# Attention and expert kernel: the prologue in another order, with pieces of query and key work between rows of the max pass

## The diff under test

Pieces 0, 1 and 2 are projected first, as soon as the first two token groups are turned; piece 3 and the values follow. Pieces 4 to 7 are projected between rows 1 to 4 of unit 0's max pass, and the late weights are turned behind row 5. ScalarE keeps the later pieces in a buffer of their own (`proj_rest`) and copies the late weights, which VectorE did; GpSimd splits and stores pieces 4 to 7, between its splits of the row maxima. The key and query biases are loaded as columns and not worked out with a product and a sum. ScalarE's queue loads the identity and the weights, GpSimd's the tables for the max pass, SyncE's the tokens; GpSimd's queue also loads the second head of unit 0, on which TensorE waits at row 4. The sum of tokens and output bias moves from the prologue to unit 4 of the loop.

```diff
@@ -34,6 +34,11 @@
 K_EXP = ROW_MAX + PARTS
 SLOTS = 4
 SAVED = (48, 16, 16, 48)
+FIRST = 4
+PIECE_BANK = (6, 0, 1, 5, 1, 2, 7, 0)
+V_BANK = (2, 7, 6, 0)
+TURN_BANK = (4, 5, 3, 4)
+W_BANK, LATE_BANK = 3, 1
 
 TC = 4
 CHUNKS = NT // TC
@@ -127,7 +132,7 @@
 
 def loads_by(m):
 
-    return sum(5 + (k % UNITS_C < SLOTS) for k in range(m % SLOTS, m + 1, SLOTS))
+    return sum(5 - 2 * (k == 0) + (k % UNITS_C < SLOTS) for k in range(m % SLOTS, m + 1, SLOTS))
...
         heads = sb("heads", [P, 2, 2, 2, QUARTER])
+        proj_rest = heads[:].rearrange("p b q k n -> p (b q) (k n)")
...
@@ -302,19 +310,17 @@
 
         @block.sync
         def _(sp):
-            sp.dma_start(w_nat[:], t["qkv_w"].rearrange("(a p) d -> p a d", p=P)).then_inc(ld_w, 16)
-            sp.dma_start(ident[:], t["c_ident"]).then_inc(ld_w, 16)
             for g in range(NT // 4):
                 s, blk = 4 * g // NB, 4 * g % NB
                 sp.dma_start(x_tok[:, 4 * g:4 * g + 4, :], t["x"][s, blk * P:(blk + 4) * P, :].rearrange(
                     "(a p) d -> p a d", p=P)).then_inc(ld_x[g], 16)
-                if g == 0:
-                    sp.dma_start(bias_all[:].rearrange("p h c d -> p (h c d)"),
-                                 t["qkv_b"].partition_broadcast(P)).then_inc(ld_bias, 16)
-            sp.dma_start(distance[:], t["c_distance"]).then_inc(ld_const, 16)
-            sp.dma_start(slope_eye[:, 0:4, :], t["c_slope_eye"][0:4].rearrange("h p n -> p h n")).then_inc(ld_const, 16)
-            sp.dma_start(k_stacks[ROW_MAX:K_EXP, :, :, :].rearrange("r k e n -> r (k e) n"),
-                         t["c_minus"].unsqueeze(1).broadcast_to([PARTS, 2 * SLOTS, N])).then_inc(ld_const, 16)
+                if g == 1:
+                    with nc.allow_non_contiguous_dma(reason="one value per partition"):
+                        for c in range(2):
+                            sp.dma_start(bias_qk[:, c:c + 1], t["qkv_b"].rearrange("(h c d) -> c h d", c=3, d=DH)[c]
+                                         .unsqueeze(2)).then_inc(ld_columns, 16)
+            sp.dma_start(bias_all[:].rearrange("p h c d -> p (h c d)"),
+                         t["qkv_b"].partition_broadcast(P)).then_inc(ld_bias, 16)
 
...
-            def load_parts(m):
+            def load_parts(m, mine=(0, 1)):
                 slot, s, half = m % SLOTS, m // (2 * UNITS_C), (m // UNITS_C) % 2
-                for e in range(2):
+                for e in mine:
...
                 save(y)
             for b in range(3):
                 sp.wait_ge(parts_saved[b], SAVED[b])
-            load_parts(0)
+            load_parts(0, (0,))
             load_parts(1)
-            for y in range(3, 8):
-                save(y)
+            save(3)
             load_parts(2)
-            sp.dma_start(slope_eye[:, 4:H, :], t["c_slope_eye"][4:H].rearrange("h p n -> p h n")).then_inc(ld_slopes, 16)
             load_max(0)
-            for b in range(4):
-                sp.wait_ge(parts_saved[b], 2 * SAVED[b])
...
@@ -396,6 +398,10 @@
                 if m + 3 < UNITS:
                     if m > 0:
                         sp.wait_ge(ring_full, EXP_PLACE[m - 1, NB - 1, 1] + 1)
+                    if m + 3 == UNITS_C:
+                        sp.wait_ge(parts_saved[3], SAVED[3])
+                    if m + 3 == PER_S * UNITS_C:
+                        sp.wait_ge(rest_saved, sum(SAVED))
                     load_tables(m + 3)
                     load_parts(m + 3)
...
         @block.gpsimd
         def _(pool):
+            pool.dma_start(distance[:], t["c_distance"]).then_inc(ld_const, 16)
+            pool.dma_start(slope_eye[:, 0:4, :], t["c_slope_eye"][0:4].rearrange("h p n -> p h n")).then_inc(ld_const, 16)
+            pool.dma_start(k_stacks[ROW_MAX:K_EXP, :, :, :].rearrange("r k e n -> r (k e) n"),
+                           t["c_minus"].unsqueeze(1).broadcast_to([PARTS, 2 * SLOTS, N])).then_inc(ld_const, 16)
             pool.dma_start(wo_nat[:], t["out_w"]).then_inc(late_w, 16)
             pool.dma_start(wq_nat[:], t["qkv_w2"].rearrange("(a p) d -> p a d", p=P)).then_inc(late_w, 16)
             pool.dma_start(wp_nat[:], t["proj_w"]).then_inc(late_w, 16)
-            pool.dma_start(out_b[:], t["out_b"].partition_broadcast(P)).then_inc(late_row, 16)
             pool.memset(v_unit[:], 0.0).then_inc(v_zeros, 1)
...
-            pool.wait_ge(late_row, 16)
-            pool.wait_ge(x_turned, NT // 4)
-            pool.tensor_tensor(x_tok[:], x_tok[:], out_b[:].unsqueeze(1).broadcast_to([P, NT, D]),
-                               ALU.add).then_inc(b_added, 1)
+            for b in range(3):
+                pool.wait_ge(parts_saved[b], SAVED[b])
+            h = head_of(0, 1)
+            pool.dma_start(k_stacks[0:PRODUCTS, 0, 1, :], k_dram[0, h].rearrange("d p n -> (d p) n").unsqueeze(
+                0).broadcast_to([PARTS, PARTS * DH, N])).then_inc(first_loaded, 16)
+            pool.dma_start(q_stacks[0:PRODUCTS, 0, HALF:N], q_dram[0, h, :, :, 0:HALF].rearrange(
+                "p d n -> (p d) n").unsqueeze(1).broadcast_to([PARTS * DH, PARTS, HALF])).then_inc(first_loaded, 16)
+
+            def split_rest(y):
+
+                s, c, half = piece(y)
+                k, b = y - FIRST, y % 4
+                cols = slice(half * 512, (half + 1) * 512)
+                pool.wait_ge(q1_ready, y + 1)
+                if k == 0:
+                    pool.wait_ge(q3_ready, FIRST)
+                pool.tensor_tensor(rest[:, y % 2, :], proj_rest[:, k, :], parts[:, b, 0, :],
+                                   ALU.subtract).then_inc(rest_left, 1)
+                pool.wait_ge(rest_left, k + 1)
+                pool.tensor_copy(parts[:, b, 1, :], rest[:, y % 2, :]).then_inc(rest_middle, 1)
+                pool.wait_ge(rest_middle, k + 1)
+                pool.tensor_tensor(parts[:, b, 2, :], rest[:, y % 2, :], parts[:, b, 1, :],
+                                   ALU.subtract).then_inc(rest_low, 1)
+                pool.wait_ge(rest_low, k + 1)
+                if c == 0:
+                    for i in range(PARTS):
+                        pool.dma_start(q_dram[s, :, i, :, cols], parts[:, b, i, :]).then_inc(rest_saved, 16)
+                else:
+                    pool.dma_start(k_dram[s, :, :, :, cols].rearrange("h d p n -> (h d) p n"),
+                                   parts[:, b, :, :]).then_inc(rest_saved, 16)
...
             def fetch(m):
 
+                if m < 2:
+                    split_rest(6 + m)
+                if m == 2:
+                    pool.dma_start(out_b[:], t["out_b"].partition_broadcast(P)).then_inc(late_row, 16)
+                if m == 4:
+                    pool.wait_ge(late_row, 16)
+                    pool.wait_ge(x_turned, NT // 4)
+                    pool.tensor_tensor(x_tok[:], x_tok[:], out_b[:].unsqueeze(1).broadcast_to([P, NT, D]),
+                                       ALU.add).then_inc(b_added, 1)
                 if m == 0:
...
-            pool.wait_ge(v_kept, NT // 4)
+            pool.wait_ge(v_kept, 2)
             copy_v(0)
             copy_v(1)
             copy_v(2)
+            pool.dma_start(slope_eye[:, 4:H, :], t["c_slope_eye"][4:H].rearrange("h p n -> p h n")).then_inc(ld_slopes, 16)
+            split_rest(4)
             split_max(0)
+            split_rest(5)
             split_max(1)
...
+            def turn_tokens(g):
+
+                pe.wait_ge(ld_x[g], 16)
+                for j in range(4):
+                    mm = pe.transpose(ps[:, TURN_BANK[g], j * P:(j + 1) * P], x_tok[:, 4 * g + j, :], ident[:])
+                mm.then_inc(x_turned, 1)
+
+            def project(y):
+
+                s, c, half = piece(y)
+                g = s * 2 + half
+                pe.matmul(ps[:, PIECE_BANK[y], :], w_t[:, c, :], x_t[:, g * 512:(g + 1) * 512],
+                          start=True, stop=True).then_inc(qk_ready, 1)
+
...
+            def project_v(g):
+
+                for j in range(4):
+                    tile = 4 * g + j
+                    mm = pe.matmul(ps[:, V_BANK[g], j * P:(j + 1) * P], x_t[:, tile * P:(tile + 1) * P], w_t[:, 2, :],
+                                   start=True, stop=True)
+                mm.then_inc(v_ready, 1)
...
+            turn_tokens(0)
+            turn_tokens(1)
             pe.wait_ge(w_kept, 3)
-            for y in range(8):
-                s, c, half = piece(y)
-                g = s * 2 + half
-                pe.wait_ge(x_kept[g // 2], g % 2 + 1)
-                if y >= 3:
-                    pe.wait_ge(qf_ready, y - 2)
-                pe.matmul(ps[:, 5 + y % 3, :], w_t[:, c, :], x_t[:, g * 512:(g + 1) * 512],
-                          start=True, stop=True).then_inc(qk_ready, 1)
-                if y % 2 == 1:
-                    gv = y // 2
-                    for j in range(4):
-                        tile = 4 * gv + j
-                        mm = pe.matmul(ps[:, 1 + gv, j * P:(j + 1) * P], x_t[:, tile * P:(tile + 1) * P],
```

(224 more changed lines are left out.)

## The computation

```python
qkv = x @ qkv_w.T + qkv_b
qkv = qkv.reshape(batch, seq_len, N_HEADS, 3 * D_HEAD).transpose(0, 2, 1, 3)
q, k, v = jnp.split(qkv, 3, axis=-1)
scale = jnp.sqrt(jnp.asarray(D_HEAD, dtype=x.dtype))
scores = jnp.einsum('bhid,bhjd->bhij', q, k) / scale
scores = scores + _alibi_bias(N_HEADS, seq_len, M_SLOPE, x.dtype)[None]
attn = jax.nn.softmax(scores, axis=-1)
out = jnp.einsum('bhij,bhjd->bhid', attn, v)
...
x = _layernorm(x + _L0_attn_ref(x, ...), axis=-1)
x = _layernorm(x + _L0_ffn_ref(x, ...), axis=-1)
```

## Baseline

| | us |
|---|---|
| median of 3 runs | 665.28 |
| lowest and highest | 664.58, 665.90 |
| the profiled execution's own time | 662.71 |
| its span in the profile | 660.9 |
| TensorE busy | 535.9 (81%) |
| VectorE busy | 406.1 (61%) |
| ScalarE busy | 342.6 (52%) |
| GpSimd busy | 194.9 (29%) |

### One profiled run, no edit

How to read it: one execution, slowest core, us unless ns; L and a number is a source line. 1 busy time by engine, 2 the same in 40 slices (tenths; PEclk the granted TensorE clock), 3 DMA queues, 4 the chain that set the end, 5 groups by cost and what they waited for, 6 DMA issues and landing times.

```text
span 660.9 us, 11452 instructions
## 1 busy us (share of the span) xinstructions
PE 535.9 (81%) x4355; PEld 286.7 (43%) x4355; DVE 406.1 (61%) x659; ACT 342.6 (52%) x662; POOL 194.9 (29%) x362
## 2 busy tenths in 40 slices
PE   4629999999999999989999999998932306999910
PEld 2302444444445454534455444453321204888710
DVE  1749877877797767798867799766053321222233
ACT  1710766766776867666766666676712111322303
POOL 4100331011125115114505004710406140445543
PEclk9955899999999999999999999998966556999965
DMA  6352123222322223222112122200100002433142
GB/s 151 95 160 56 48 62 106 83 84 80 112 88 67 95 74 109 62 82 70 51 45 60 53 75 65 65 24 2 34 16 32 0 13 65 129 109 103 56 135 64
DMA packets 49808, 47.61 MB, mean 72 GB/s; under 512 B 14442, under 2 KB 40020, under 8 KB 49755
## 3 DMA queue, kind: packets, MB, share of 16 engines
q1 hardware_dynamic: 45483, 36.97, 19.6%
q0 software_dynamic: 4272, 9.94, 4.4%
HBM read 31.86 MB, written 16.06 MB: 73 GB/s over the span
## 4 chain that ended last, share of the span: by engine, by line
PE 69%; DVE 15%; DMA 4%; ACT 3%; issue 3%; POOL 2%; SPq 2%; ACTq 0%; POOLq 0%; DVEq 0%
PE ps L669 32%; PE ps L707 16%; DVE row_max L1055 7%; PE ps L835 5%; PE ps L847 5%; PE ps L672 4%; PE ps L733 1%; DMA x_tok<-in_x 1%; DVE heads L1107 1%; DMA q_dram<-parts 1%; ACT probs L912 1%; PE ps L751 1%; PE ps L721 1%; DVE x_tok L1259 1%; DVE stats L1075 1%
## 5 line engine op out<-in xcount | busy, mean ns | idle before, releaser
L1055 DVE TENSOR_REDUCE row_max<-ps 128x1 f32<-128x1024 f32 x256 | 297.5, 1212 | 80.9 <-PE ps L672 42.0
L912 ACT ACTIVATE probs<-ps 128x512 f32<-128x512 f32 x512 | 268.0, 606 | 105.4 <-PE ps L672 66.1
L669 PE MATMUL ps<-k_stacks,q_stacks 96*128 96x512 bf16 x512 | 170.2, 399 | 24.1 <-DVE wv_t L1048 18.7
L669 PE MATMUL ps<-q_stacks,k_stacks 99*128 99x512 bf16 x512 | 164.6, 384 | 4.3 <-ACT probs L912 2.7
L707 PE MATMUL ps<-probs,v_unit 128*32 128x256 f32 x2048 | 124.4, 384 | 0.0
L672 PE MATMUL ps<-distance,slope_eye 128*128 128x128 bf16 x512 | 114.8, 224 | 0.0
L669 PEld LDWEIGHTS ps<-k_stacks,q_stacks 96*128 96x128 bf16 x512 | 44.6, 100 | 109.1 <-issue 43.4
L707 PEld LDWEIGHTS ps<-probs,v_unit 128*32 128x32 f32 x2048 | 60.3, 110 | 54.2 <-issue 10.8
L669 PEld LDWEIGHTS ps<-q_stacks,k_stacks 99*128 99x128 bf16 x512 | 48.9, 98 | 57.7 <-ACT probs L912 20.9
L672 PEld LDWEIGHTS ps<-distance,slope_eye 128*128 128x128 bf16 x512 | 50.7, 99 | 24.8 <-issue 1.4
L469 POOL COPY v_unit<-v_all 128x128 f32<-128x128 f32 x32 | 9.6, 303 | 163.0 <-PE ps L707 138.0
(11 more groups left out here) (162 smaller groups left out, 391.1 us busy)
## 6 DMA issues: line engine op xcount, KB each, us to landing
k_stacks<-k_dram SPq DMA_DIRECT2D x64, 144.0 KB
q_stacks<-q_dram SPq DMA_DIRECT2D x64, 72.0 KB
k_stacks<-in_c_alibi_k SPq DMA_DIRECT2D x32, 96.0 KB
w<-in_w SPq DMA_DIRECT2D x12, 256.0 KB, 3.0
xd<-blank POOLq DMA_DIRECT2D x8, 325.0 KB, 2.7
probs<-xd SPq DMA_DIRECT2D x8, 325.0 KB, 3.8
out_dram<-out_t SPq DMA_DIRECT2D x16, 128.0 KB
yt<-zeros POOLq DMA_DIRECT2D x4, 512.0 KB, 3.0
```

The costliest lines, as they stand in the source:

```text
L669: mm = pe.matmul(out, lhs, rhs, start=True, stop=not on_diagonal)
L912: act.activation(probs[:, k % KEPT, HALF * e:HALF * (e + 1)], ps[:, n % RING, :], ACT.Exp).then_inc(ring_read, 1)
L1055: dve.tensor_reduce(row_max[:, m % 2, i:i + 1], max_pair(k).rearrange("p a n -> p (a n)"), AX.X, ALU.max).then_inc(mx_used, 1)
```

## Measured

Change in run time: -2.7%.

The changed kernel took 647.66 us (median of four executions, 645.26 to 649.99), the kernel before 664.93 us (664.22 to 665.90) beside it: a ratio of 0.9734, 95% interval 0.9701 to 0.9766. The four executions lie in two pairs, 645.26 and 645.72, 649.61 and 649.99, so the median stands between two levels; the profiled execution is the fastest, 645.26 us with a span of 643.1 us.

What follows compares the result with a forecast made beforehand. A chain of transfers before the first row of the max pass, not an engine, was taken as the bound. Removing 18.8 us and adding 6 us gave 12.8 us less: 652.5 us predicted, range 646 to 658.

Steps and rivals of the forecast that it cites:

- What the change removed: Before the first row of the max pass: a chain of transfers, not an engine, bounds it; together 18.8 us go.
- The early start: At the projections' start: two token groups and the weight load leave the path; start near 8.5 us, 5.3 us earlier.
- The stretch from the third store to row 0: Before row 0: of 18.2 us, two issues and a landing remain, about 4.7 us, so 13.5 us go.
- the work added between the rows: Rows 1 to 5: four projections about 6.5 us, late transposes near 1, slack takes 1 to 2; 6 us come back.
- GpSimd as the way to a slower kernel: Pieces 4 to 7 ahead of row maxima: 24 us, near 676 us; spread, 1 or 2 at most; slower 0.04.

## Review

### Why the prediction was right, and which term was mis-sized

**What the change removed.** The prediction said that TensorE's first row of the max pass waits on a chain of transfers and not on an engine, and that the change takes most of it away. That was right and is the main cause: row 0 started at 45.28 us before and at 27.22 after, 18.06 us earlier, and from the main loop on the two kernels take the same time (595.8 and 595.7 us). The larger part of it is the condition that all eight pieces and the late weights be kept before row 0. With the later projections in front of row 0 and that condition put back, the kernel took 655.42 us; without it 645.83 us. Row 0 stood at 37.18 and 26.82 us. The condition costs 9.6 us because piece 7, the last, needs the buffer that the store of piece 3 has still to leave, and that store is issued behind the first stack loads. One step of the prediction was misread here: it said that the fifth piece (piece 4) waits for its buffer until 40.77 us. The fifth, sixth and seventh had their first parts made from 24.04, 25.80 and 27.56 us on; it was the eighth (piece 7) that waited, until 40.85. The transfer and its end were right, so the sum did not suffer.

**The early start.** The prediction put the first projection at 8.5 us and 5.3 us earlier; it came at 7.71, and the third store landed 6.4 us earlier (20.70 instead of 27.06). Two things carry it together. With all four token groups turned first, row 0 came 3.7 us later in the profile (span 647.2 instead of 643.1), though the median rose by only 1.9 us, to 649.61. With the loads put back on one queue in their old order the kernel took 652.27 instead of 647.66 us. The three queues alone, added to the kernel before, gave nothing (665.16 against 665.40 us): there the projections still waited for the last group, and it came 1.1 us later. The prediction took both parts as one step, so it did not miss here. No run took the bias columns back alone; the scaled bias was ready at 9.19 us, before the first piece was kept at 9.86.

**The stretch from the third store to row 0.** The prediction put it at 4.7 us, two issues and a landing like a store's 2.80 us. It took 6.5: the stack load was on the chain for 5.36 us, with four more stack loads issued behind it on its queue by 25.7 us and two beside it on GpSimd's. The two errors are of opposite sign: the start gained 1.1 us more than forecast, this stretch lost 1.8 us of its forecast gain, and 18.06 us were removed against a forecast of 18.8.

**The term that was mis-sized: the work added between the rows.** The prediction added 6 us for four projections and the late transposes, from two projections of the prologue that took 3.25 us together (1.63 each) and a clock of 0.50 in the old rows (TensorE busy 17.92 of 19.81 us). The same trace had the next two projections at 1.88 us together. The rows grew by 0.4 us only, and by 1.0 us against the same kernel with this work in front of row 0 (20.20 and 19.23 us). In the profile of the changed kernel the first inserted projection took 1.58 us, the clock then went from its lower to its upper level (0.95 of full speed from 30 to 36 us), and the three others took 0.86 us each. At full clock a row needs 0.50 us of TensorE (0.22, 0.06 and 0.22) and with a projection 1.36, against the 1.15 us at which VectorE's rows follow one another there (six in 6.88 us): 0.21 us over. At half clock a row and a projection are 1.12 and 1.63, 2.75 us, against 1.24 us a row in the kernel before: 1.5 us over, in four rows about the 6 us forecast. So the mechanism, added TensorE work against VectorE's pace, was right and the clock was not. Where the clock rose later the rows were longer. With the loads back on one queue the first two inserted projections ran at half clock, the first of them with its row took 2.67 us, and the sixteen rows 21.56 us instead of 20.20. An estimate from this 2.67 us gives 5.7 us for four such rows. That it is no free work even then is shown by the kernel that made each inserted projection twice: 652.65 us, 5.0 us more. The extra 4.3 us of matmul are all in the rows, which took 24.70 us instead of 20.20.

That the inserted work itself lifted the clock is argued, not shown. For it: in all four profiled kernels with projections between the rows, the clock rose before the third of them; in the kernel before it stayed at 0.50 through all rows with TensorE 90% busy, and with the projections moved in front it fell to 0.50 at about 30 us and stayed there through the rows. No run held the inserted work and the lower clock together through all four rows. The Trainium skill, "TensorE: Matmul & The Clock Gate", section "What's actually happening", says that the lower clock is the default and that activity of the array releases it. The trace agrees in that the clock rose under work without a pause (it was 0.95 with TensorE busy 6.00 of 6.00 us), and in the kernel before it rose at the start of the main loop (TensorE busy 7.50 of 7.50 us from 65.10 us, granted clock 0.59 there and 1.00 behind it). In the old rows TensorE worked and paused in turn and the clock stayed at the lower level.

**GpSimd as the way to a slower kernel.** The prediction named it, at 676 us if all its pieces stood ahead of the row maxima, and expected 1 or 2 us at most. It did not happen: GpSimd stood idle 1.72 us before the first split of row maxima and 4.54 us before the second, and a piece of three passes took 3.1 us (forecast 3.4) and the issue of its stores 1.6 (forecast 2.5).

**Sum.** Removed 18.1 us (forecast 18.8), added 0.4 (forecast 6), 17.7 us less in the main loop's start and 17.8 in the span; by medians 17.3 us less, against 12.8 forecast. The measured 647.66 us lies in the range of 646 to 658, near its lower end; the profiled execution's 645.26 us lies below it. That two errors of the removed time nearly cancel is luck; that the sum came out 4.5 us too cautious is the mis-sized term. What sets the 4 us between the two levels of the changed kernel's executions stays open, as the one profiled lies on the lower level. Two other profiled executions that were long for their kernels, one with the three queues alone (665.22 us) and one with the loads back on one queue (653.14 us), show the lower clock for longer in a later stretch: there 16 matmuls of the experts took 7.62 us instead of 5.97 in the kernel before, and 32 of the main loop 3.37 us instead of 1.86.

### What to carry to other kernels

When an engine waits long before its first repeated work, list what its first step really needs, and let it start on that; the condition "everything kept" was worth 9.6 us here, most of it the wait for a store that was issued behind other loads. Look in the trace which piece waits, and for which store: here it was the last piece, not the first one whose buffer is used again. Spread loads and order of work belong together: the new queues in the old order gained nothing, and the new order did not reach its full gain with the old queues. Work put between the steps of a loop that another engine bounds should be costed at both clock levels, since the clock may rise while it runs: here four projections were forecast at 6 us for the lower level, and cost 1 us with three of the four at the upper.

### What the runs showed of the hardware

- Loads issued from three queues did not bring the last tokens sooner: their group was turned at 14.00 us instead of 12.92, and the weights at 7.12 instead of 4.29.
- TensorE, busy 17.92 of 19.81 us in the old rows, stayed at a granted clock of 0.50. With fp32 projections between the same rows it was at 0.95 from 30 to 36 us, and it was still 1.00 from 36 to 40 us, with TensorE busy 2.36 of 4.00 us. So the busy share alone did not set the level.
- The last of the three 128 KB transfers of a store, issued behind stack loads on the same queue, was on the chain for 8.84 us. The third store, 384 KB with no stack loads ahead of it, took 2.81 us.
- At half clock a projection of 512 columns in fp32 took 1.63 to 1.71 us, at full clock 0.86. Sixteen rows without inserted work took 19.81 us at a clock of 0.50 and 19.23 at a mean of 0.57.
- In the prologue of the kernel before, two projections took 3.25 us from 13.83 us on and the next two 1.88 us from 17.81 on, though the profile gives a granted clock of 1.00 for both stretches.
